# A slot one-hot laid out by pairs of tiles in the sorting stage of a graph network

### What is the reference?

```python
h = x @ W_in + b_in                                   # 6250 x 128
for w1, b1, w2, b2, m1, c1, m2, c2 in layers:         # 4 layers
    m = concatenate([h[row], h[col]], axis=1)         # per edge, row = src, col = dst
    m = silu(silu(m @ w1 + b1) @ w2 + b2)             # 64 values per edge
    agg = segment_sum(m, row, num_segments=6250)
    z = silu(concatenate([h, agg], axis=1) @ m1 + c1) @ m2 + c2
    h = h + z
out = layernorm(x + h @ W_out + b_out)
```

### What does the change do?

`picks` goes from [slot, tile] to [pair of tiles, slot, tile of the pair]. The columns that the placement of one tile moves then stand two bf16 elements, 4 bytes, apart. The table of slot numbers `iota_m` shrinks from [144, 30] to [144, 2], and VectorE writes `picks` in one instruction as before, 4,320 elements a partition, with both inputs now repeated: the slot numbers over the 15 pairs, and the two slots of a pair over the 144 slot numbers. `osd` keeps its layout.

```diff
-            iota_m = sb("iota_m", [P, CS, TG], BF16, early)
+            iota_m = sb("iota_m", [P, CS, 2], BF16, early)
...
-                picks = sb("picks", [P, 2, CS, TG], BF16, work)
+                picks = sb("picks", [P, 2, TG // 2, CS, 2], BF16, work)
...
-                                          (iota_m[:, :, :], [[1, CS], [0, TG]], 1, 0)):
+                                          (iota_m[:, :, :], [[1, CS], [0, 2]], 1, 0)):
...
-                V.tensor_tensor(picks[:, s, :, :], iota_m[:, :, :], bc(idx[:, at], [P, CS, TG], 1),
+                V.tensor_tensor(picks[:, s, :, :, :], bc(iota_m[:, :, :], [P, TG // 2, CS, 2], 1),
+                                bc(idx[:, at].rearrange("p (k u) -> p k u", u=2), [P, TG // 2, CS, 2], 2),
                                 ALU.is_equal).then_inc(picks_set, 1)
...
-                    last = mm(put_ps[0:ROWS, s, :], osd[:, s, :, t], picks[:, s, :, t], start=t == 0, stop=t == TG - 1)
+                    last = mm(put_ps[0:ROWS, s, :], osd[:, s, :, t], picks[:, s, t // 2, :, t % 2], start=t == 0, stop=t == TG - 1)
```

More of the change, by code:

```diff
@@ L64, in build_gnn @@
     LEAD = BG + 2
-    assert L % 2 == 0 and NBA % NSG == 0 and 1 < ETAIL <= P and N % P and NB <= 64 and BG <= 32
+    assert L % 2 == 0 and NBA % NSG == 0 and 1 < ETAIL <= P and N % P and NB <= 64 and BG <= 32 and TG % 2 == 0
     MEAN = max(E - N, 0) / (NB * NQ)
```

### What does the profiler show before the change?

The page is one execution under the profiler, slowest core; times in us unless marked ns, Lnnn a source line. Parts: engine busy times, 40 slices in busy tenths (PEclk is TensorE's granted clock), DMA queues, the critical chain, the costliest instruction groups (busy, mean ns, idle before and its releaser), DMA issues.

```text
span 4707.8 us, 153280 instructions
## 1 busy us (share of the span) xinstructions
PE 4122.5 (88%) x61934; PEld 3261.7 (69%) x61934; DVE 3602.5 (77%) x6196; ACT 1883.5 (40%) x3570; POOL 387.1 (8%) x518
## 2 busy tenths in 40 slices
PE   4799993299999994999999949999999499999994
PEld 4344441288888872888888728888887288888872
DVE  3666667299999972899999728999998289999983
ACT  1000000155555532555555325555554255555540
POOL 1000000100000001000000011000000110000000
PEclk8555555599999996999999969999999699999996
DMA  2000000245455532445555324455553154555531
GB/s 57 1 0 0 1 0 8 69 153 153 152 153 152 152 89 61 148 152 153 152 152 153 94 50 150 152 152 152 152 153 104 44 149 153 152 153 152 153 100 28
DMA packets 408933, 512.61 MB, mean 109 GB/s; under 512 B 141933, under 2 KB 199310, under 8 KB 408718
## 3 DMA queue, kind: packets, MB, share of 16 engines
q1 hardware_dynamic: 396917, 501.52, 36.4%
q0 software_dynamic: 7040, 7.10, 1.1%
q10 hardware_dynamic: 4860, 2.48, 0.2%
HBM read 493.12 MB, written 17.82 MB: 109 GB/s over the span
## 4 chain that ended last, share of the span: by engine, by line
PE 82%; issue 11%; DVE 3%; POOL 1%; DMA 1%; ACTq 1%; ACT 0%; POOLq 0%; DVEq 0%; SPq 0%
PE psum L1051 82%; ACTq L932 1%; POOL tab_a L514 1%; POOL tab_b L519 1%; DMA aggT<-in_x_dram 0%; DVE oh L634 0%; DMA gath<-dst_table,g_idx 0%; DMA spill_g<-dst_table,spill_at 0%; DVE a_i L661 0%; DMA records<-rec,pos_i 0%; DVE osd L666 0%; DVE recv L711 0%; POOL gath L498 0%; ACT xT L951 0%; DVE spill_d L704 0%
## 5 line engine op out<-in xcount | busy, mean ns | idle before, releaser
L1016 ACT ACTIVATE msg<-psum 128x512 f32<-128x512 f32 (+1 forms) x1000 | 554.4, 554 | 1078.6 <-PE psum L1051 1078.6
L1051 PE MATMUL psum<-pick,rows 125*64 125x512 bf16 (+1 forms) x6000 | 779.6, 368 | 217.8 <-ACT rows L997 217.8
L1051 PE MATMUL psum<-w_sb,s 128*128 128x128 f32 x7208 | 969.1, 275 | 1.2 <-ACT s L1033 1.2
L1051 PEld LDWEIGHTS psum<-w_sb,s 128*128 128x128 f32 x7208 | 948.5, 192 | 22.3 <-ACT s L1033 1.6
L1051 PEld LDWEIGHTS psum<-pick,tab_b 128*64 128x64 bf16 x36000 | 840.6, 113 | 164.8 <-issue 1.2
L1051 PE MATMUL psum<-pick,tab_b 128*64 128x80 bf16 (+5 forms) x36000 | 859.0, 199 | 0.0
L1051 PE MATMUL psum<-msg,pick_t 128*128 128x192 bf16 x7200 | 815.9, 254 | 12.0 <-DVE msg L854 12.0
L849 DVE TENSOR_TENSOR msg_r<-msg 128x512 f32<-128x512 f32 (+1 forms) x1000 | 635.9, 636 | 208.8 <-ACT msg L1020 201.9
L824 DVE TENSOR_SCALAR pick<-ids_bc,part 128x2048 bf16<-128x2048 bf16 (+1 forms) x1000 | 700.0, 700 | 45.3 <-DMA ids_bc<-dst_rows_d 41.0
L1006 ACT ACTIVATE s<-psum 128x512 f32<-128x512 f32 (+1 forms) x1000 | 557.8, 558 | 322.8 <-PE psum L1051 322.3
L1051 PEld LDWEIGHTS psum<-msg,pick_t 128*128 128x128 bf16 x7200 | 636.9, 147 | 51.2 <-issue 13.3
(11 more groups left out here) (227 smaller groups left out, 2479.5 us busy)
## 6 DMA issues: line engine op xcount, KB each, us to landing
ids_bc<-src_rows_d SPq DMA_DIRECT2D x800, 256.0 KB, 3.1
ids_bc<-dst_rows_d SPq DMA_DIRECT2D x800, 256.0 KB, 3.6
ids_bc<-src_rows_d SPq DMA_DIRECT2D x200, 128.0 KB, 2.7
ids_bc<-dst_rows_d SPq DMA_DIRECT2D x200, 128.0 KB, 3.0
msg<-dst_table SPq DMA_DIRECT2D x216, 32.0 KB, 1.7
src_table<-pick SPq DMA_DIRECT2D x40, 156.2 KB
dst_table<-pick SPq DMA_DIRECT2D x40, 156.2 KB
spill_g<-dst_table,spill_at POOLq DMA_INDIRECT x200, 3.3
```

What stands on the lines that cost most here:

```text
L1016: A.activation(msg[:, s, 0:tiles, :].rearrange("p t e -> p (t e)"), z_ps[:, s, 0:tiles * EH], ACT.Silu).then_inc(msg_set, 1)
L1051: return nc.tensor.matmul(o, a, b, start=start, stop=stop)
```

### How long did it take before?

| What | Value |
|---|---|
| Median of 3 runs | 4715.37 us (4711.45 to 4717.51) |
| Profiled execution, its time and its span | 4709.57 us, 4707.8 us |
| TensorE matmul busy (`PE`), whole span | 4122.5 us, 88% |
| VectorE busy (`DVE`), whole span | 3602.5 us, 77% |
| 400 to 500 us of the span: PE busy, DVE busy, granted TensorE clock | 94.82 us, 68.23 us, 0.50 |
| 700 to 800 us of the span: the same | 49.07 us, 72.86 us, 0.50 |
| 900 to 1000 us of the span: the same | 67.78 us, 62.41 us, 0.81 |

### What was predicted before the run?

TensorE was taken to bound the sort; with the placement cut from 7.6 to about 4 us, the loop limits groups at 7.97 instead of 10.65 us: 2.7 us over 54 groups, about 145 us less, 4572 us, range 4535 to 4670.

### What happened to the run time?

New time over old: 0.9606, so faster.

The changed kernel takes 4531.29 us (median of 4 runs, 4524.85 to 4532.55) where the kernel before took 4716.44 us in the same runs: a ratio of 0.9606, 95% interval 0.9589 to 0.9623, or 185 us less. The range that was given, 4535 to 4670 us, misses it by 4 us.

The account below looks back on a forecast made before the run.

Parts of the forecast that it names:

- The cause: In the sort's placement, moving columns 60 bytes apart slow each matmul to about 0.253 us; 4 bytes apart gives 0.12 to 0.15.
- the moving read and not the stationary one: In the placement, the moving read at 60 bytes was taken as limit; if the stationary read limits, gain 0 to 45 us.
- the quick matmuls it rested on: Elsewhere at the same clock, 36 matmuls, each with a 128-column load and 50 adjacent moving columns, take 1.68 us together.
- VectorE would not pay: The rewritten one-hot stays near 2409 ns; otherwise, at a third of VectorE's rate, 7.2 us and about 4800 us in all.
- 2.7 us less a group, over 54 groups: In the sort, minima 10.65 us apart come to 7.97 us apart, saving about 145 us over 54 groups.
- its floor: Loop of one-hot, count, rank and minimum, 7.97 us right after a bucket boundary, becomes the sort's limit.
- the clock's rise: In the sort, the prediction read the granted clock at 0.50 and counted no gain from a higher one.

### Why was the prediction right in its cause and too small in its sum?

**What had been said.** TensorE bounds the sort; the placement matmuls, 144 moving columns in 0.253 us, run at about half the rate of a column a cycle because the moving columns stand 60 bytes apart; closer columns bring them to 0.12 to 0.15 us; the loop of one-hot, count, rank and minimum then becomes the limit at 7.97 us a group instead of 10.65; 54 groups save 2.7 us each, 145 us, for 4572 us (4715 less 145 is 4570; the difference is of no weight). The loop is VectorE's bucket one-hot, TensorE's count and rank of the edges, and VectorE's minimum over the ranks.

**The cause was right.** The main cause of the 185 us is that the moving read of a placement matmul no longer pays for the spacing of its columns: 0.118 us a matmul at the same clock of 0.50 where it was 0.253 us, with the stationary operand as it was. Changing the stationary operand alone to 4 bytes left 0.253 us and the time (ratio 1.0003). Moving columns 12 bytes apart gave 0.202 us and 4630 us, 20 bytes 0.267 us and 4733 us. That it was the moving read and not the stationary one had been a choice, with no row that tells them apart: the quick matmuls it rested on had adjacent columns in both operands. There luck helped. The Trainium skill ("SBUF — State Buffer", section "Door 1: The DMA port swizzle") says that SBUF has lines of 16 bytes, that full bandwidth needs at least two accesses to a line, and that each access which crosses to a new line pays. The order of the four times agrees with the condition of two: 4 bytes apart, four columns lie in a line of that size (0.118 us), 12 bytes apart one or two (0.202 us), 20 and 60 bytes apart one (0.267 and 0.253 us). The lines themselves no run here shows, and the rule doesn't say why 20 bytes cost more than 60. The section also gives 8 bf16 elements as a stride that is free; 6 elements were not free here (0.202 us), and the measurement decides.

**That VectorE would not pay was right.** The slot one-hot by pairs took 2408 ns, before 2409. Its inner runs of two elements cost nothing.

**What failed was the step "2.7 us less a group, over 54 groups".** One figure, a regular group's period less that of the group right after a boundary, was laid over all 54. The sort has four kinds of group: regular ones; every ninth, a boundary, where VectorE does extra work; the group right after a boundary; and the last ten, for which no later group is prepared. The table takes the time from the start of one slot one-hot (`picks`) on VectorE to the next, in the two traces:

| Groups | Number | Before, us each | After, us each | Less in all, us | At 2.7 us each |
|---|---|---|---|---|---|
| regular | 33 | 10.66 | 7.36 | 108.8 | 89.1 |
| at a boundary of 9 | 5 | 18.63 | 11.04 | 38.0 | 13.5 |
| right after one, and the first of all | 5 | 7.84 | 7.84 | 0.0 | 13.5 |
| last ten | 10 | 9.70 | 6.43 | 32.7 | 27.0 |
| before the first, after the last | | | | 5.4 | |
| sum | | | | 184.9 | 143.1 |

The sum falls some 42 us short: 24 at the boundaries, 20 in the regular groups, 6 in the last ten and 5 at the two ends were missed, and 14 were counted that were not there.

- *The boundaries* are the largest part that was missed, 24 us. Every nine groups VectorE needs a small sum (`stri`) that TensorE computes behind the placement in its queue, so at a boundary VectorE waits for a placement that elsewhere runs beside its own work. Timeline before, 410 to 442 us, and after, 328 to 346 us:

```profile
422.50 7.69 PE L1051 MATMUL psum<-picks,osd 128*128 128x144 bf16 x30
...
430.01 0.22 PE L1051 MATMUL psum<-over,stri 65*65 65x51 bf16 x1
...
430.26 0.21 DVE L655 TENSOR_SCALAR over<-psum 9x51 bf16<-9x51 f32 x1 [6.85 <-PE psum L1051]
```

```profile
340.01 3.41 PE L1052 MATMUL psum<-picks,osd 128*128 128x144 bf16 x30 [1.02 <-issue]
...
343.25 0.19 PE L1052 MATMUL psum<-over,stri 65*65 65x51 bf16 x1
...
343.49 0.21 DVE L655 TENSOR_SCALAR over<-psum 9x51 bf16<-9x51 f32 x1 [0.34 <-PE psum L1052]
```

  VectorE's wait went from 6.85 to 0.34 us, 6.5 us at this boundary, where one gained 7.6 us on average.
- *The group right after a boundary* gained nothing, as no placement stood in its way before either. The prediction took its floor from this very group and then counted the gain for it too.
- *The regular groups* gained 3.3 us each where 2.7 had been put, because the floor is not fixed. It was read at the granted clock of 0.50, and the clock rose: in 22 of the 33 groups count and rank ran fast enough that VectorE never waited, and the period is VectorE's own work, 7.16 us; the other 11 took 7.6 to 7.8 us. With only 14 of the 30 tiles placed and the columns still 60 bytes apart, a placement equally short, the clock stayed at 0.50, the regular groups took 7.84 us, and the kernel 4550 us. The risen clock is therefore worth about 20 us, 33 x (7.84 - 7.36) = 16 of them in the regular groups and 5 x (11.81 - 11.04) = 4 at the boundaries, which took 11.81 us there; the other 165 us come from the shorter placement itself. The prediction put the clock's rise at nothing, without a reason, and without it the time would have been about 4550 us, inside the range.
- *The last ten groups* have no bucket one-hot and no count ahead of them, so VectorE's work and thus the floor is lower, 6.43 us. Nine of them gained 3.6 us or a little more; the one right after the last boundary stood at 6.43 us before as well.

### What carries over to other kernels?

Where one operand of many small matmuls is read across an interleaved layout, compare its time with its columns at the granted clock: 0.253 us for 144 columns at 1.2 GHz, where a column a cycle makes 0.12, was the sign, and grouping so that neighbouring columns share a few bytes (two tiles, 4 bytes) bought it back at no cost to the writer, while six tiles, 12 bytes, bought back only 38% of it. When a resource on the path gets shorter, count its gain separately for each kind of iteration: steady ones up to the next limit, boundaries where it stood exposed, and those where it never stood in the way. A floor read at a low granted clock holds only as long as the clock does.

### What did the runs show of the hardware that was not expected?

- The granted clock did not follow TensorE's busy share in the profile. Before, TensorE was busy 95 of 100 us and stood at 0.50 through the whole sort; with 14 of the 30 tiles placed it was busy 82 of 100 us at 0.50; after the change it is busy 67 to 70 of 100 us and the clock averages 0.76 to 0.78, rising inside placements and falling around the pauses behind them: once while TensorE idled between a rank and its placement, once just after it had taken up a count again. With columns 12 or 20 bytes apart it stayed at 0.50 like before. What lifts it no run here shows.
- A stationary operand with columns 60 bytes apart kept up even at 1.00: 8 weight loads of 128 columns in 0.5 us, one about every 0.06 us, and the 144 moving columns, 4 bytes apart, kept that pace too. At 0.50, a moving operand 60 bytes apart needs 0.253 us for its 144 columns, where one 4 bytes apart takes 0.118.
- 20 bytes between moving columns are a little worse than 60: 0.267 against 0.253 us.
- Runs of two elements are free for VectorE where they lie one behind the other (2408 ns for `picks`), but writing `osd` by pairs, its source read in pairs 60 bytes apart, took 1418 ns instead of 933.
